# Feature stage of an attention and mixture-of-experts layer: the second half of the previous tile is issued before the first half of the current one

## The diff under test

In both loops `emit_mid_A` of the tile moves behind `emit_mid_B` of the tile before. The parts themselves stay as they are, and so do the buffers.

```diff
         for t in range(8):
-            emit_mid_A(0, t)
             if t:
                 emit_mid_B(0, t - 1)
+            emit_mid_A(0, t)
             emit_mid_F(0, t)
             emit_ln1_tile(1, t, True, None, lnxsA,
                           lambda: W(ar_x1, "lnxs", 57344, 65536),
@@
         emit_wo_wdma(0)
         for t in range(8):
-            emit_mid_A(1, t)
             if t:
                 emit_mid_B(1, t - 1)
+            emit_mid_A(1, t)
             emit_mid_F(1, t)
             emit_mod_jb(8 + 2 * t)
             emit_mod_jb(9 + 2 * t)
```

## The computation

```python
mod = (silu(c) @ wmod).reshape(4, 6, 1, -1)          # 2048 x 12288 weights
sa, ca, ga, sb, cb, gb = mod[:, 0], ..., mod[:, 5]
h = layernorm(x) * (1 + ca) + sa
q, k, v = h @ Wq.T + bq, h @ Wk.T + bk, h @ Wv.T + bv   # then rotary on q, k
def feat(x, R):
    x = x / norm(x)
    p = einsum('...d,ed->...e', x, R)
    return concatenate([sin(p), cos(p)], -1) / sqrt(F)
kv = einsum('bhsf,bhsd->bsfd', feat(k, R), v)
out = einsum('bhsf,bsfd->bhsd', feat(q, R), kv)
x = x + ga * (out @ Wo.T + bo)
x = x + gb * moe(layernorm(x) * (1 + cb) + sb)
```

## The kernel as it stood

| what | value |
|---|---|
| time before, median of 2 runs | 4058.49 us (3988.95 and 4128.02) |
| profiled execution: its time | 3980.52 us |
| profiled execution: span of its slowest core | 3979.0 us |
| spans of the cores | 3918.8 to 3979.0 us |
| TensorE matmul busy | 2513.4 us (63%) |
| VectorE busy | 1355.0 us (34%) |
| ScalarE busy | 380.6 us (10%) |
| GpSimd busy | 169.7 us (4%) |
| landing of a load of modulation weights, median | 19.0 us |

### One profiled run, no edit

One profiled execution on the slowest core, in us unless ns is written; L12 is line 12 of the kernel. 1 busy time (PEld: TensorE's weight loads), 2 busy tenths in 40 slices (PEclk: granted clock), 3 DMA queues, 4 the chain that ended last, 5 costly groups with the idle time before them and its releaser, 6 DMA issues.

```text
span 3979.0 us, 32239 instructions; the slowest of 8 cores (3918.8 to 3979.0 us)
## 1 busy us (share of the span) xinstructions
PE 2513.4 (63%) x10824; PEld 1084.0 (27%) x10824; DVE 1355.0 (34%) x2504; ACT 380.6 (10%) x422; POOL 169.7 (4%) x294
## 2 busy tenths in 40 slices
PE   3359621125952222295369868995899679986886
PEld 1124210112421111032134323442344223432332
DVE  0456265665514243345522112221132122221203
ACT  0111212211111111101200000000000000000000
POOL 0000000000001001000000000000000000000000
PEclk8569855557975655596579888997899889998998
DMA  9513100003332524620044585339643774448547
GB/s 165 107 43 64 24 26 25 16 25 66 64 66 48 98 45 85 145 53 1 0 93 77 107 228 157 69 64 216 214 81 70 150 256 107 90 94 224 163 79 266
DMA packets 84940, 395.10 MB, mean 99 GB/s; under 512 B 7184, under 2 KB 7440, under 8 KB 75312
## 3 DMA queue, kind: packets, MB, share of 16 engines
q0 software_dynamic: 41536, 208.26, 30.3%
q1 hardware_dynamic: 33696, 146.98, 10.6%
q10 hardware_dynamic: 9552, 37.80, 2.6%
HBM read 538.26 MB, written 46.20 MB: 147 GB/s over the span
## 4 chain that ended last, share of the span: by engine, by line
PE 50%; DMA 23%; DVE 15%; issue 8%; ACT 3%; DVEq 0%; POOL 0%; ACTq 0%; POOLq 0%; SPq 0%
PE pb L1034 23%; PE pb L612 9%; PE pb L1110 8%; DMA AW<-wmod 8%; DMA AW<-w2i 5%; DMA AW<-w2scr 3%; PE pb L902 3%; DMA AW<-w1i 3%; DVE AMS L780 2%; DMA w2scr<-AW 2%; DVE AMS L1122 2%; PE pb L429 2%; PE pb L578 1%; PE pb L548 1%; DVE AHT L583 1%
## 5 line engine op out<-in xcount | busy, mean ns | idle before, releaser
L1034 PE MATMUL pb<-AHT,AW 128*128 128x512 bf16 x4608 | 1015.6, 383 | 65.6 <-DMA AW<-w1i 47.8
L1110 PE MATMUL pb<-AW,AOT 128*128 128x512 bf16 x2304 | 585.4, 419 | 287.6 <-DMA AW<-w2i 151.6
L1034 PEld LDWEIGHTS pb<-AHT,AW 128*128 128x128 bf16 x4608 | 453.0, 99 | 628.1 <-issue 100.4
L1110 PEld LDWEIGHTS pb<-AW,AOT 128*128 128x128 bf16 x2304 | 239.6, 106 | 633.4 <-issue 420.5
L612 PE MATMUL pb<-AW,AHT 128*128 128x512 bf16 x1536 | 351.4, 382 | 0.0
L1122 DVE TENSOR_TENSOR AMS<-pb,AMS 128x2048 f32<-128x2048 f32 x40 | 91.7, 2292 | 717.5 <-PE pb L1110 714.0
L429 PE MATMUL pb<-AW,scol 128*1 128x512 bf16 x384 | 134.9, 529 | 234.5 <-DMA AW<-wmod 234.5
L578 PE MATMUL pb<-identf,AX 128*128 128x128 f32 x256 | 99.1, 445 | 282.0 <-ACT AX L539 230.5
L1058 ACT ACTIVATE AMS<-AMS 128x1024 f32<-128x1024 f32 x64 | 67.8, 1059 | 1473.0 <-DVE AMS L1055 1473.0
L1060 DVE TENSOR_TENSOR AMS<-pb,AMS 128x1024 f32<-128x1024 f32 x64 | 78.4, 1225 | 365.8 <-PE pb L1034 365.8
L1055 DVE TENSOR_TENSOR AMS<-pb,AMS 128x1024 f32<-128x1024 f32 x64 | 78.4, 1225 | 337.5 <-PE pb L1034 337.5
(11 more groups left out here) (148 smaller groups left out, 1666.6 us busy)
## 6 DMA issues: line engine op xcount, KB each, us to landing
AW<-w2scr SPq DMA_DIRECT2D x54, 2048.0 KB, 9.0
AW<-wmod POOLq DMA_DIRECT2D x24, 2048.0 KB, 19.0
w2scr<-AW ACTq DMA_DIRECT2D x18, 2048.0 KB
AW<-w1i POOLq DMA_DIRECT2D x32, 1024.0 KB, 9.1
AW<-w3i POOLq DMA_DIRECT2D x32, 1024.0 KB, 8.7
AW<-w2i POOLq DMA_DIRECT2D x16, 2048.0 KB, 23.0
AX<-xin SPq DMA_DIRECT2D x16, 1024.0 KB, 5.5
AW<-wqt POOLq DMA_DIRECT2D x4, 2048.0 KB, 18.2
```

Source lines behind the costliest of these rows:

```text
L1034: ins = tt.matmul(pu[:, th * 512:(th + 1) * 512], slot(sl)[:, ic * 128:(ic + 1) * 128], ahtb[:, ic * 1024 + th * 512: ic * 1024 + (th + 1) ...
L1110: ins = tt.matmul(pw[:, ob * 512:(ob + 1) * 512], hebuf[:, hc * 1024 + tau * 128: hc * 1024 + tau * 128 + 128], slot(ws)[:, ob * 512:(ob + ...
```

## Timing with the edit

Run time went down by 2.1%.

| | before | both loops in the new order |
|---|---|---|
| median of all runs | 4010.08 us (3959.03 to 4177.6, 10 runs) | 3905.57 us (3871.72 to 4104.12, 11 runs) |
| ratio, runs of a disturbed die left out | 1 | 0.9793, 95% interval 0.9744 to 0.9842 |
| span of the slowest core in the profiled execution | 3979.0 us | 3875.5 us |
| spans of the eight cores | 3918.8 to 3979.0 us | 3828.3 to 3875.5 us |

A forecast was written before the change was run, and what follows sets the result against it. The prediction took the first loop as a VectorE chain and the second as a chain through mid_B and the weight loads it gates. 22 lost and 92 won gave -70 us, from 3988.95 to 3919 us, range 3875 to 3970.

The forecast's parts named there:

- The chain of the second loop: Second loop: mid_B, value copies, weight loads and matvecs run round, with mid_A on the chain too; mid_B gates the loads.
- 92 us for seven rounds: Second loop: with mid_B first the loads start 13.2 us sooner in each of seven rounds, 92 us won.
- Does it fit under the load?: Second loop: mid_A 13.2 us, wait and difference 3.19 + 1.23, ScalarE operations 6, about 24 us against 26.65.
- 22 us lost in the first loop: First loop: VectorE stands 3.2 us ahead of the subtraction in seven tiles, as mid_B no longer covers ScalarE's two conversions.
- the strongest way to the other side: Second loop: weight loads stretch by the full 13 us beside other work, nothing is won, the 22 us stay: 4011 us.
- The sum: Whole kernel: 22 - 92 = -70 us, from 3988.95 us to 3919 us, a ratio of 0.982.
- The chances: Whole kernel: faster by over 2% 0.30, within 2% 0.68, slower by over 2% 0.02.

## Review

### Why the prediction held, and where it was off

**The main cause.** Both loops swapped made the kernel 2.1% faster, because in the second loop 13.2 us of VectorE work a round (mid_A, which normalizes q and k) moved from the chain to under the loads of modulation weights. These could not start before mid_B of the tile before (its joins and small matmuls) was done, since they stand behind the value copies in the queue of GpSimd, and the copies wait for mid_B's matmuls to free their buffer. The matvecs of the second loop spanned 391.6 us in place of 492.6, a gain of 101 us, and with the second loop alone swapped 393.2. The first loop, which has no loads to hide under, gave 22 to 24 us back. What shows the cause is the cross of two edits: when the loads are issued ahead of the value copies, the old order spans 356.9 us and the new 392.4. The new order then loses 35.5 us, 8.3 of them by slower hand-overs between TensorE and VectorE in that execution, which had nothing to do with it. It wins only as long as the loads are late.

**The chain of the second loop.** The prediction read it as mid_B, value copies, weight loads, matvecs, mid_A, and said that mid_B gates the loads. That is what the runs showed: with the loads ahead of the copies and nothing else changed the kernel took 0.959 of the time before.

**92 us for seven rounds.** Measured 101, or 14.4 us a round in place of 13.2, of which mid_A is 13.3 on average. Over rounds and cores the time from the issue of the loads to the end of the second group of matvecs fell from 31.9 to 31.2 us, as the second group took 5.05 us on average in place of 5.57, at a mean granted clock of 0.75 in place of 0.65. mid_B itself took 18.60 us in place of 18.82 over the eight tiles, by faster hand-overs that are not the order's doing. That is 0.9 us more a round; the last 0.2 I did not trace. The term was 9% too small and its mechanism right.

**Does it fit under the load?** The estimate was 24 us for mid_A, the open wait, the subtraction and the ScalarE operations, against 26.65. In one round of the slowest core they ran from 1216.95 to 1240.8, which is 23.9 us, and the second load was waited for until 1245.51. ScalarE was barely free in time for the first modulation block (L745, the last operation of mid_F, ended at 1240.8, and L446, which reads the block, began at 1240.87), so there was little room left. In 39 of 56 rounds the second group of matvecs was still released by the load, so the fit holds for most rounds and not for all.

**22 us lost in the first loop.** The forecast took 3.2 us for each of seven tiles, as VectorE would stand ahead of the subtraction until ScalarE's two conversions are done. The profiles of before and after show 14.6, and the term seems a third too large. It was not: the wait stood in every tile, 3.19 us, where before it stood in the first alone, and the profile of the kernel before fell in an execution with slower hand-overs between TensorE and VectorE than that of the kernel after. These are measured by the step of the small matmuls in mid_B, from one copy of the result to the next. At a step of 1.22 us the first loop took 571.2 us in the new order (with the first loop alone swapped) and 548.8 in the old (the kernel before, profiled again). At a step of 1.07 us the pair is 556.1 (both loops swapped) and 532.3 (old order, early loads). That is 22.4 and 23.8 us.

**The loads are not stretched by what now runs beside them.** This was the strongest way to the other side, worth 13 us a round. From the issue of the loads to the start of the second group of matvecs, the mean over seven rounds and eight cores was 26.34 us before and 26.14 after. So it did not happen. The Trainium skill, "SBUF — State Buffer", section "SBUF: two separate sides", warns of a case of this: a transfer issued on GpSimd can look blocked while VectorE runs an operation in a mode that uses two ports, since GpSimd is then locked out of the pair that both share and cannot write the descriptors. No run here shows whether operations of mid_A ran in such a mode. With mid_A running from the moment of the issue this case's trace shows no delay, by the 26.34 and 26.14 us.

**The sum.** Forecast were 22 - 92 = -70 us and 3919 us. With the first loop compared at the same step it is 23.8 - 101.0 = -77 us; some 1.5 us of the 101 are the faster hand-overs of mid_B too (7 x 0.22). The spans of the two profiles differ by 98.3 us on average, and the rest, some 21 us, is 9.2 us of faster hand-overs in the first loop (541.5 - 532.3), 4.4 us ahead of it, 5.7 us in the layer norm and the gate, and 1.8 us in the experts. Most of this does not come from the change: in eight profiles of six kernels the layer norm with the gate took 196.4 to 197.6 us where one part of the hand-over was in its one state and 201.2 to 203.3 where it was in the other, with both orders in each group, and the stretch ahead of the first loop went the same way; the 1.8 us stay open. The ratio of 0.9793 agrees with the forecast 0.982 within its interval, 0.9744 to 0.9842. The absolute 3919 us was higher than the least times after, five of which are 3871.7 to 3878.4 us. It started from 3988.95 us, and four of the times before are 3959.0 to 3964.4, so the base was some 25 us too high; the lowest times differ by some 86 us, not by 70. Both terms had their mechanism right; that the ratio came so close is in part luck, as the hand-overs of a timed run are not known. The chances leaned to "within 2%", and the ratio lies at the edge of that, with an interval on both sides of it.

### What to carry to other kernels

When a transfer is waited for in a loop, look for what it waits for before it is issued: here the buffer had been free for 36 us on average when the first load of a round was issued, but the load stood in a queue behind small copies whose buffer a later part still used. Work that the transfer does not need goes behind the part that frees its issue, and it is covered up to the length of the transfer; but issuing the transfer ahead of the copies won more (0.959 against 0.9694 for the reordering in the same loop) and needed no change of order. The same swap costs where there is nothing to hide under, as in the first loop (22 to 24 us), so two loops that share their code are to be judged one by one.

### What was not expected of the hardware

The time that TensorE and VectorE need to hand a small tile to one another differs between profiled executions of the same kernel, and is the same on all eight cores of one. One round of mid_B, small matmul, product, small matmul, copy, took 1.11 us in one profiled execution of the kernel before and 1.22 in another, and 1.07 in other kernels with the same instructions; the first loop went with it, 532.3 to 548.8 us for the same code. The Trainium skill, "Perfetto Trace Analysis", section "Per-instruction lifecycle: what the profiler-reported window actually captures", says that waiting for a semaphore and its propagation lie outside the window that the profiler reports. The rows agree: the operations are equally long, 0.29 us, and only the idle time between them differs, 0.59 and 0.73 us. The difference comes in two parts that vary by themselves. From the end of VectorE's product to the start of the matmul that reads it the median was 0.15, 0.25 or 0.36 us. From the start of a matmul of L800 to the start of VectorE's copy it was 0.44 us in four profiles and 0.37 in the other four, and the four with 0.37 are those in which the last part of the layer norm in the first loop (its transposes and copies, behind L536) took 12.3 us in place of 11.5. The steps of 1.07, 1.11, 1.18 and 1.22 us are four combinations of the two. The granted clock is not the cause: it was 0.50 during mid_B in all eight profiles, and the matmuls took 0.26 to 0.27 us in all. Nor does the kernel set it (the same one had 1.11 and 1.22), nor the chip alone, as kernels run one after the other on one chip had 1.07 and 1.22; what does stays open. For the reading of profiles it means that two of them can differ by 10 to 20 us in stages with many small hand-overs though the code there is the same; a third kernel with the same code in that stage tells.

The other one is small. The second group of 16 matvecs of a block took 3.61 us in some rounds and 5.30 us, or up to 6.56, in others. In the kernel after:

```profile
1290.03 5.54 PE L429 MATMUL pb<-AW,scol 128*1 128x512 bf16 x16 [3.98 <-DMA AW<-wmod]
1298.97 3.61 PE L429 MATMUL pb<-AW,scol 128*1 128x512 bf16 x16 [0.35 <-DMA AW<-wmod]
...
1399.21 5.56 PE L429 MATMUL pb<-AW,scol 128*1 128x512 bf16 x16 [2.10 <-DMA AW<-wmod]
1408.74 5.30 PE L429 MATMUL pb<-AW,scol 128*1 128x512 bf16 x16 [0.84 <-DMA AW<-wmod]
```

The granted clock decides between the two lengths. The view of busy time by stretch gives it for the two second groups, behind the busy time of TensorE and the number of matmuls (1.00 is 2.4 GHz, 0.50 is 1.2 GHz, and 0.68 a mix of the two levels):

```profile
1298.97:1302.58 3.61, 3.61 (x16) 1.00 0.00 0
1408.74:1414.04 5.30, 5.30 (x16) 0.68 0.00 0
```

In all eight profiles the length of a group times its granted clock is 3.56 to 3.61 us. Of the 56 second groups that follow a mid_B none ran wholly at 1.00 before, and 16 did after. These 16 began 1.4 to 3.6 us after the first group had ended; before, that pause of the matvecs was 3.2 to 10.4 us. A short pause was not enough, as other second groups of the kernel after with 2.2 to 3.6 us were long. This is the 0.5 us a round by which the mean of the second group fell.
